# Attention stage of a transformer layer on eight cores: DVE evacuations emitted behind the next square, two broadcast buffers, merges behind the scores, first LayerNorm scaling on ACT

## The edit

- `a_bc` has two halves, by group; the V columns of the second head of a pair are read with one column ahead of them and land on partitions 64 to 127, its sum on row 63. Each fetch and each broadcast becomes two transfers. The queue for the one broadcast buffer (`turn`) goes. The five steps come 2, 5, 6, 8 and 11 turns after the group's end instead of 1, 4, 5, 7 and (at the earliest) 10.
- The DVE's copies of V and the adds of the merges are held in a list and emitted after the next square, or when their PSUM bank is wanted.
- A merge's matmul is emitted behind the scores of a unit and no longer between the matmuls of a chain.
- Weight tiles have six slots while the largest value is sought (three of them in `g_x`), three later; loads come 4 turns after a take instead of 2, stores 4 instead of 2.
- The scaling of the first LayerNorm moves from DVE to ACT, with one more small operation on POOL. The load of the row tile two ahead goes in the output projection.
- The first Q/K weights and the first `a_xT` tile come in halves.

```diff
-        a_bc = at("a_bc", 1024, F32, R3 + 24576)
+        a_bc = at("a_bc", 2 * 512, F32, R3 + 24576)
...
+        held = []
+        def evacuate(bank=None):
+            while held and (bank is None or any(b == bank for b, _ in held)):
+                held.pop(0)[1]()
         def take_bank():
             i = bank_i[0] % 2
+            evacuate(i)
...
-                    yield 1.0 + merge_some(cc)
+                    yield 1.0
...
-                ev = P.op("vector", lambda E: E.tensor_copy(
-                    V4[:, x0:x0 + 8, 0:64], ps.rearrange("p (h d) -> p h d", h=8)),
-                    waits=[tok, k_ones])
-                bank_free[bi] = ev
+                def move():
+                    bank_free[bi] = v_tok[(s, hf, tt)] = P.op("vector", lambda E: E.tensor_copy(
+                        V4[:, x0:x0 + 8, 0:64], ps.rearrange("p (h d) -> p h d", h=8)),
+                        waits=[tok, k_ones])
+                held.append((bi, move))
...
+        def w_slot(k):
+            return k % 6 if k < 64 else k % 3
...
         def w_take(k):
-            for i in range(k, k + 2):
-                w_load(i)
-            after_ticks(2, lambda: w_load(k + 2))
-            return (k % 3) * 1024
+            w_fill(k)
+            after_ticks(4, w_fill)
+            return w_tile(k)
+        def w_fill(upto=None):
+            while w_next[0] < len(w_src) and not w_busy[w_slot(w_next[0])]:
+                if upto is not None and w_next[0] > upto:
+                    return
+                w_load(w_next[0])
+                w_next[0] += 1
...
+            def add():
+                tb = P.op("vector", lambda E: E.scalar_tensor_tensor(
...
-                after_ticks(2, store)
+                stores[i] = store
+                after_ticks(4, store)
...
+            held.append((bi, add))
...
             if n < NT:
+                ta = P.op("scalar", lambda E: E.activation(
+                    x, x, AF.Identity, bias=g_mv[:, q * 4 + 2:q * 4 + 3],
+                    scale=g_mv[:, q * 4 + 3:q * 4 + 4]), waits=[ln_wait.pop(n)])
...
                 x_load(n + 1)
-                x_load(n + 2)
...
             def spread_out():
-                st["d4"] = P.dma("sync", msem("bc"), lambda E: E.dma_start(
-                    out=a_bc[0:64, :], in_=d_rec[b:b + 1, :].broadcast_to([64, 1024])),
-                    waits=[st["d3"], bc_free[0]])
-                after_ticks(3, scale)
+                for hd in range(2):
+                    st[2 + hd] = P.dma("sync", msem(f"bc{hd}{b}"), lambda E, hd=hd: E.dma_start(
+                        out=a_bc[hd * 64:hd * 64 + 64, b * 512:(b + 1) * 512],
+                        in_=d_rec[b:b + 1, hd * 512:(hd + 1) * 512].broadcast_to([64, 512])),
+                        waits=[st["d3"], bc_free[b]])
...
-            after_ticks(1, fetch)
-            after_ticks(4, recip)
-            after_ticks(5, put)
-            after_ticks(7, turn)
+            after_ticks(2, fetch)
+            after_ticks(5, recip)
+            after_ticks(6, put)
+            after_ticks(8, spread_out)
+            after_ticks(11, scale)
...
                 emit_scores(u)
+                merge_some(1.0 - (cols_left - u_cols(u)) / cols_all)
             if 2 <= u <= NU + 1:
                 emit_square(u - 2)
+            evacuate()
             run_due()
```

More of the change, by code:

```diff
@@ L232, in load_wqk, with load_first, part, rows @@
             pr, sl = gp % NP, gp % 2
-            k_wqk[gp] = P.dma("gpsimd", msem(f"wqk{sl}"), lambda E: E.dma_start(
+            k_wqk[(gp, 0)] = k_wqk[(gp, 1)] = P.dma("gpsimd", msem(f"wqk{sl}"), lambda E: E.dma_start(
                 out=a_wqk[:, sl * 2048:(sl + 1) * 2048], in_=d_wqk[pr, :, :]), waits=after)
+        def load_first():
+            def part(which):
+                k_wqk[(0, which)] = P.dma("gpsimd", msem(f"wqkf{which}"), lambda E: E.dma_start(
+                    out=a_wqk[:, which * 1024:(which + 1) * 1024],
+                    in_=d_wqk[0, :, which * 1024:(which + 1) * 1024]))
+            def rows(c):
+                k_xT[(0, 0, c)] = P.dma("gpsimd", msem(f"xTf{c}"), lambda E: E.dma_start(
+                    out=a_xT[:, c * 2048:(c + 1) * 2048], in_=d_xT[0, 0, :, c * 2048:(c + 1) * 2048]))
+            part(0)
+            rows(0)
+            rows(1)
+            part(1)
         def load_wv(s, hf, after=()):
@@ L284, in __init__ @@
                 self.key, self.left, self.gen, self.after = key, cost, gen, after
+                self.done = 0
         def pump(budget):
@@ L296, in pump @@
                     c.left -= 1
+                    c.done += 1
                     budget -= step
@@ L399, in build_program, with w_tile, w_done @@
         w_tok = {}
-        w_free = [None, None, None]
+        w_free = [None] * 6
+        w_busy = [False] * 6
+        w_next = [0]
+        def w_slot(k):
+            return k % 6 if k < 64 else k % 3
+        def w_tile(k):
+            sl = w_slot(k)
+            return a_w[:, sl * 1024:(sl + 1) * 1024] if sl < 3 else g_x[:, (sl - 2) * 1024:(sl - 1) * 1024]
         def w_load(k):
-            if k >= len(w_src) or k in w_tok:
-                return
             src, p0, pn = w_src[k]
-            sl = k % 3
+            sl = w_slot(k)
+            w_busy[sl] = True
             w_tok[k] = P.dma("sync", msem(f"w{sl}"), lambda E: E.dma_start(
-                out=a_w[p0:p0 + pn, sl * 1024:(sl + 1) * 1024], in_=src),
-                waits=[w_free[sl], k_xT[(0, 3)]])
+                out=w_tile(k)[p0:p0 + pn, :], in_=src), waits=[w_free[sl], k_xT[(0, 3, 0)]])
         def w_take(k):
-            for i in range(k, k + 2):
-                w_load(i)
-            after_ticks(2, lambda: w_load(k + 2))
-            return (k % 3) * 1024
+            w_fill(k)
[7 more added lines that the diff above has]
+                w_next[0] += 1
+            assert upto is None or w_next[0] > upto
+        def w_done(k, tok):
+            w_free[w_slot(k)] = tok
+            w_busy[w_slot(k)] = False
         def do_absmax(i):
@@ L419, in do_absmax @@
             am_tok[0] = P.op("vector", lambda E: E.tensor_reduce(
-                g_am[:, i:i + 1], a_w[:, o:o + 1024], AX, ALU.max,
+                g_am[:, i:i + 1], o, AX, ALU.max,
                 apply_absolute_value=True), waits=[w_tok[i]])
-            w_free[i % 3] = am_tok[0]
+            w_done(i, am_tok[0])
         am_tok = [None]
@@ L468, in build_program @@
         wz_tok = {}
-        mg = {"done": 0, "seen": 0, "took": 0, "want": 0, "of": 1}
+        stores = {}
+        mg = {"done": 0, "took": 0, "want": 0}
         def quant_round(i):
@@ L484, in merge_half @@
             i, hf = divmod(m, 2)
-            wt, sl, o = i // 32, i % 2, ((69 + i) % 3) * 1024
+            wt, sl = i // 32, i % 2
             if m == 0:
                 quant_round(0)
-            if hf == 0 and i >= 2:
-                assert i - 2 in wq_st
+            if hf == 0 and i - 2 in stores:
+                stores[i - 2]()
+            evacuate(bank_i[0] % 2)
             bi, ps, free = idle_bank()
@@ L498, in merge_half, with finish @@
                       waits=[lo_tok[0], k_lo[0], k_lo[1], free])
[L499 to L505, removed]
+            z = w_tile(69 + i)[:, hf * 512:(hf + 1) * 512]
+            def add():
+                tb = P.op("vector", lambda E: E.scalar_tensor_tensor(
+                    a_wb[:, sl * 1024 + hf * 512: sl * 1024 + (hf + 1) * 512],
+                    z, MAGIC, ps, ALU.subtract, ALU.add), waits=[tp, wz_tok[i], wb_st[sl]])
+                bank_free[bi] = tb
+                if hf == 1:
+                    finish(tb)
+            def finish(tb):
+                w_done(69 + i, tb)
                 dst = d_wfcb[i // 4, :, (i % 4) * 1024:(i % 4 + 1) * 1024] if wt == 0 else d_wpb[i - 32, :, :]
                 def store():
+                    if stores.pop(i, None) is None:
+                        return
                     wb_st[sl] = P.dma("sync", msem(f"wb{sl}"), lambda E: E.dma_start(
@@ L511, in store, with merge_some @@
                     wq_st[i] = wb_st[sl]
-                after_ticks(2, store)
+                stores[i] = store
+                after_ticks(4, store)
                 quant_round(i + 1)
[L516 to L521, removed]
+            held.append((bi, add))
+        def merge_some(part):
+            if not chains or mg["took"] >= mg["want"] * part:
+                return
+            c = chains[0]
+            if c.key[0] in ("qk", "v") and 1 <= c.done <= 6:
                 mg["took"] += 1
@@ L576, in ln_stats @@
                 waits=[t])
-            ln_wait[n] = P.op("gpsimd", lambda E: E.tensor_tensor(
+            t = P.op("gpsimd", lambda E: E.tensor_tensor(
                 g_mv[:, q * 4 + 3:q * 4 + 4], g_mv[:, q * 4 + 2:q * 4 + 3], g_nh[:, :], ALU.pow),
                 waits=[t, k_nh])
+            if n < NT:
+                t = P.op("gpsimd", lambda E: E.tensor_scalar(
```

(85 more changed lines are left out.)

26 lines of the change are left out of this document (9 added, 17 removed).

## What the kernel has to compute

```python
q, k, v = heads(x @ w_qkv.T)
p = softplus(q @ k.T * 64 ** -0.5) ** 2 * causal
o = (p / (p.sum(-1) + 1e-9)) @ v
x = layernorm(x + o @ w_proj.T + b_proj)
Wq = clip(round(W / s), -128, 127) * s      # s = max|W| / 127, for W_fc and W_proj
h = gelu(x @ Wq_fc.T + b_fc + 2 * (x @ A_fc.T) @ B_fc.T)
x = layernorm(x + h @ Wq_proj.T + b_proj2 + 2 * (h @ A_proj.T) @ B_proj.T)
```

## The kernel as it stood

| | before |
|---|---|
| median of 3 runs | 2143.85 us (2142.18 to 2145.31) |
| the profiled execution's own time, its span | 2140.47 us, 2138.9 us |
| spans of the eight cores | 2126.6 to 2138.9 us |
| PE busy | 1929.6 us (90%) |
| DVE, ACT, POOL busy | 1042.4, 855.0, 448.2 us |
| mean granted TensorE clock | 0.964 to 0.967 of full speed |

### One profiled run, no edit

How to read it: one execution, slowest core, us unless ns; L and a number is a source line. 1 busy time by engine, 2 the same in 40 slices (tenths; PEclk the granted TensorE clock), 3 DMA queues, 4 the chain that set the end, 5 groups by cost and what they waited for, 6 DMA issues and landing times.

```text
span 2138.9 us, 26841 instructions; the slowest of 8 cores (2126.6 to 2138.9 us)
## 1 busy us (share of the span) xinstructions
PE 1929.6 (90%) x8834; PEld 759.0 (35%) x8834; DVE 1042.4 (49%) x1613; ACT 855.0 (40%) x1026; POOL 448.2 (21%) x515
## 2 busy tenths in 40 slices
PE   6897987888987899999867889999999999999998
PEld 2332332222322333322222234444444444444443
DVE  2675887766689777788759731111110101020202
ACT  2464765765422466677533421212222121313130
POOL 1121221221156412222225421111010101010201
PEclk9998998999999999999978999999999999999999
DMA  8656554357466443344485465020202111110101
GB/s 130 149 135 146 155 150 131 100 128 149 122 188 181 131 112 116 114 124 128 125 222 163 133 191 169 30 69 30 70 30 59 40 50 50 50 60 20 60 10 49
DMA packets 118023, 228.35 MB, mean 107 GB/s; under 512 B 59282, under 2 KB 59538, under 8 KB 115186
## 3 DMA queue, kind: packets, MB, share of 16 engines
q1 hardware_dynamic: 109042, 195.03, 30.2%
q0 software_dynamic: 8848, 31.63, 8.7%
HBM read 182.21 MB, written 58.98 MB: 113 GB/s over the span
## 4 chain that ended last, share of the span: by engine, by line
PE 72%; DVE 10%; DMA 8%; issue 6%; POOL 2%; ACT 2%; SPq 0%; DVEq 0%; POOLq 0%; ACTq 0%
PE ps_s L924 20%; PE ps_a L976 10%; PE ps_f L976 10%; PE ps_a L718 8%; PE ps_f L341 8%; PE ps_s L674 6%; PE ps_f L365 5%; DVE a_ph L700 3%; DMA a_bc<-recscr 3%; PE ps_f L616 3%; DVE a_QO L776 2%; DMA recscr<-g_rec 2%; PE ps_f L497 2%; DMA g_den<-a_nd 1%; ACT a_ph L685 1%
## 5 line engine op out<-in xcount | busy, mean ns | idle before, releaser
L685 ACT ACTIVATE a_ph<-ps_s 128x1024 bf16<-128x1024 f32 (+1 forms) x576 | 560.7, 976 | 506.8 <-PE ps_s L674 505.4
L931 ACT ACTIVATE b_h<-ps_s,g_bfc,g_scl 128x512 bf16<-128x512 f32 x256 | 199.1, 778 | 649.1 <-PE ps_s L924 649.1
L924 PE MATMUL ps_s<-b_xT,b_Wfc 128*128 128x512 bf16 x2048 | 444.0, 379 | 0.0
L718 PE MATMUL ps_a<-a_ph,a_V 128*65 128x512 bf16 (+3 forms) x1280 | 354.0, 366 | 94.4 <-DVE a_ph L700 73.5
L700 DVE TENSOR_TENSOR a_ph<-a_ph 128x1024 bf16<-128x1024 bf16 (+1 forms) x576 | 399.9, 719 | 24.9 <-ACT a_ph L685 12.8
L341 PE MATMUL ps_f<-a_xT,a_wqk 128*128 128x512 bf16 x1024 | 307.5, 396 | 35.5 <-DMA a_xT<-xT 16.9
L692 POOL TENSOR_TENSOR a_ph<-a_ph,g_mask 128x256 bf16<-128x256 bf16 x256 | 196.4, 785 | 498.6 <-ACT a_ph L685 497.7
L981 DVE SCALAR_TENSOR_TENSOR g_x<-ps_a,g_scl,g_x 128x512 f32<-128x512 f32 x32 | 24.0, 751 | 566.1 <-PE ps_a L976 566.1
L924 PEld LDWEIGHTS ps_s<-b_xT,b_Wfc 128*128 128x128 bf16 x2048 | 200.4, 98 | 241.6 <-issue 0.2
L674 PE MATMUL ps_s<-a_QO,a_K 64*128 64x512 bf16 (+3 forms) x1280 | 226.3, 367 | 2.6 <-ACT a_QO L351 2.5
L976 PE MATMUL ps_a<-b_Wp,b_h 128*128 128x512 bf16 x1024 | 224.4, 379 | 0.0
(11 more groups left out here) (47 smaller groups left out, 937.1 us busy)
## 6 DMA issues: line engine op xcount, KB each, us to landing
a_w<-wfc SPq DMA_DIRECT2D x64, 512.0 KB, 5.7
a_w<-wpF SPq DMA_DIRECT2D x64, 512.0 KB, 4.5
a_bc<-recscr SPq DMA_DIRECT2D x64, 256.0 KB, 4.4
g_x<-x SPq DMA_DIRECT2D x32, 512.0 KB, 4.0
x1scr<-g_x SPq DMA_DIRECT2D x32, 512.0 KB, 4.0
g_x<-x1scr SPq DMA_DIRECT2D x32, 512.0 KB, 3.2
out<-g_x SPq DMA_DIRECT2D x32, 512.0 KB, 2.6
a_wqk<-wqk POOLq DMA_DIRECT2D x16, 512.0 KB, 7.4
```

The source lines that it names most:

```text
L685: s_read[sl] = P.op("scalar", lambda E: E.activation(dst, src, AF.Softplus, scale=HS ** -0.5), waits=[tok, ph_av[q]])
L718: tok = P.op("tensor", lambda E, c0=c0, n=n, off=off, x0=x0, hd=hd, fin=fin: E.matmul(ps_a[0:65, hd * 512 + c0: hd * 512 + c0 + n], V4[:, ...
L924: tok = P.op("tensor", lambda E, cc=cc, c0=c0: E.matmul(ps, b_Wfc[:, c0:c0 + 128], b_xT[:, (g % 2) * 4096 + cc * 512:(g % 2) * 4096 + (cc ...
L931: h_tok[(g, f)] = P.op("scalar", lambda E: E.activation(b_h[:, f * 512:(f + 1) * 512], ps, AF.Gelu, bias=g_bfc[:, f:f + 1], scale=g_scl[:, ...
```

## A guess before measuring

PE was taken to set the time, with slack only in the attention and DVE limiting the rest. Savings of 40, 18 and 8 us made 66, plus 16 from the clock: 82 us, so 2062 us, range 2018 to 2112.

## Timing with the edit

The kernel needs nearly the same time, 0.47% more.

The changed kernel takes 2154.57 us (median of 6 runs) against 2144.51 us for the kernel before: ratio 1.0047, interval 1.0031 to 1.0062. It is slower by half a per cent. The medians here are over all runs; the ratios leave out runs in which the cores of one die or both ran slowed down, which happens to any kernel now and then. The cores also differ more: their spans run from 2119.3 to 2153.4 us (2126.6 to 2138.9 before), with a mean of 2134.5 us against 2131.3.

A forecast was written before the change was run, and what follows sets the result against it.

The forecast's parts named there:

- a bit over half of the 73.5 us to go: Attention: PE's 73.5 us wait for the square, in 32 stalls, was to lose 40 us through the second broadcast buffer.
- The way named to the other side: Doubled small transfers and deeper weight prefetch lengthen transfers, DVE stalls grow, held adds delay banks: 2170 us; slower given 0.08.
- 18 us in the output projection: Output projection: moving the first scaling from DVE to ACT saves 18 of PE's 26.5 us wait for the add.
- 8 us of small bank waits: Held evacuations and merges placed behind the scores were to save some 8 us of small PSUM bank waits.
- 16 us from the clock: Attention: PE's clock, 0.90 and 0.83 in two stretches, was to come back in part, an estimated 16 us gain.
- the last normalisation: PE's wait for the last normalisation, 19.4 us, was to keep its length: no gain counted.

## Afterwards

### Why the prediction was wrong

The prediction was 2062 us, faster; the kernel took 2154.57 us.

**The main cause: 16,384 more small pieces in the normalisation.** The change fetches the sums of the two heads apart and lays each group's 1024 sums out as 2 x 4 values per partition, so fetch and store go in 256 pieces of 16 bytes each instead of 128 of 32. Put alone into the kernel before, these pieces (with the fetch as two transfers) cost 2.5% (2194.04 us against 2141.22). Taken out of the changed kernel, with the number of transfers kept, they give 2.1% back (2113.32 us). What the rest of the change brings, some 1.6% over the kernel before, was more than eaten by them. The new normalisation itself is no loss: without its small pieces the kernel is at 0.9837 of the time before, with the old normalisation and all else changed at 0.9936 (2128.8 us).

**How the pieces become time, as far as the traces show.** The store's median to landing goes from 1.7 to 3.5 us, and the fetch's from 2.2 to 3.6 us. DVE takes its work in order; it stands at the reciprocal and at the scaling until the transfers land: 66.9 us a core before, 116.7 us after, 89.6 us with the pieces halved. Behind it in the queue stand the square and the copy of the second head's product and sums, which PE needs. The Trainium skill says the same of the queues ("PSUM — Partial Sum Buffer", "Engine vs sequencer instructions": the queues of ScalarE, VectorE and GpSimdE are strict FIFO). The traces agree: the longest stall of PE ahead of the attention-times-V product on the slowest core, 10.7 us, ended with DVE's first instruction after such a wait. SP stands as well: it waits for the store to land for 86.1 us a core before, 163.6 us after and 119.0 us with the pieces halved, and the transfers behind wait with it. What PE loses by the pieces is spread over many names: with the pieces halved its waits fall from 207.0 to 179.3 us a core, and only 11 us of that lie ahead of the attention-times-V product. How much goes by DVE and how much by SP and the other transfers was not separated. With one more turn between the steps DVE's waits fell as far (89.7 us) and the kernel took 2162.94 us, but there the buffers of the copies ran out.

**The step that failed: "a bit over half of the 73.5 us to go".** This was the largest term of the sum, 40 us less waiting of PE for the square, because a second broadcast buffer and later steps were to shorten DVE's stalls. The prediction saw that each transfer becomes two, counted no cost for it in the sum, and left it to the other side. The wait for the square did fall, by 22 us a core (72.6 to 50.4). But the same product then waited for the copy of the second head (11.9 to 30.8 us) and for the reciprocal (5.2 to 9.2 us), both on DVE: 92.0 us before and 92.3 us after in all, with the copies of V. A saving in one name of a wait is no saving while the engine behind it stands as long. With the pieces halved, the sum is 81.1 us (43.0 for the square, 32.5 for the copy, 3.7 and 1.9), so even then only 11 us of the 40 came. The longer wait for the copy does not come from the pieces, then. It comes with the rest of the new normalisation: with the old one and all else changed it is 15.1 us, and the square's is 65.0 us. Which part of it delays the copy stays open.

**The way named to the other side was the one taken, in part.** It said that doubled small transfers and deeper weight loads lengthen the transfers and that DVE's stalls grow by half of 75 us, for 2170 us. On the slowest cores they grew from 75.2 to 137.0 us. It was given too small a chance: a transfer cut into more and smaller pieces was taken to cost nothing, with no row that showed it. The deeper weight loads alone did not make the loss: they stayed in the run with the old normalisation, which took 2128.8 us.

**18 us in the output projection: hardly any of it came.** DVE was relieved as forecast (123.77 to 96.86 us busy of 150), but PE's wait for the add went only from 27.7 to 25.3 us a core. DVE now waits for POOL's bias add (3.4 to 21.3 us), and POOL for the load of the row tile. The change issues this load half a row tile later; with its issue put back, that wait fell to 12.1 us and the kernel took 2162.71 us, slower still. What holds the load is the store of the scaled tile that had its slot: SP, which issues the load, waits for it 14 times from 600 to 750 us (64.4 us in all on one core, 49.4 before, 75.5 with the issue put back). The change also moved that scaling and store half a tile later; no run puts them back alone, so their share is not shown. With the pieces halved, DVE's wait was 15.4 us and PE's 22.9 us.

**8 us of small bank waits: none came.** PE's waits for ACT's copies of K and Q rose from 5.5 to 12.0 us a core, those for DVE's merges and V copies went from 30.1 to 29.4 us.

**16 us from the clock: the sign was wrong.** The mean granted clock fell from 0.965 to 0.962, while PE's waits rose from 195.7 to 207.0 us a core. Span times the missing share is 74 us before and 82 us after, 66 us with the pieces halved. TensorE has two levels, 1.2 and 2.4 GHz, and the lower one appears where PE had stood: on core 3 the 10 us from 1270 us, right after PE had been idle for 7.25 us behind the attention, have a mean granted clock of 0.74 (the column ahead of the last two).

```profile
1270.00:1280.00 10.00, 9.23 (x33) 3.76 (x34) 0.00 (x0) 4.98 (x7) 2.99 (x2) 0.74 1.06 345
```

**A loss that was not foreseen: 12 us behind the attention.** Of these, 7.6 us come from one instruction. The last row tile's scaling, now on ACT, waits 11.23 us for POOL ahead of the FFN's activations, and PE waits 6.1 us a core for those; on DVE the same wait (11.2 us on one core) held up nobody. With this one scaling back on DVE, PE's wait for the activations is gone and the stretch from the last softplus to the end took 921.3 us instead of 928.9 (916.7 before).

**Right:** the last normalisation was counted as no gain, and PE's wait for it went from 17.0 to 14.9 us only.

Left open: whether the fetch's or the store's pieces weigh more (only the store's landing follows their number closely: 1.7 and 2.3 us with the large pieces, 3.5 and 4.0 with the small), and how much of the loss came through other transfers, which also landed later: with the pieces in the kernel before, the weight loads' medians rose from 5.7 and 4.5 to 6.2 and 5.6 us, and DVE's waits for them from 23.1 to 31.5 us, against 43 us for the normalisation's own.

### What to carry to other kernels

When a layout change touches a transfer of a few kilobytes, count its contiguous pieces and not its bytes or its instructions: the same 4 KB in 16-byte pieces instead of 32-byte ones (and the fetch in two transfers) cost the kernel before 53 us. Read a wait of PE by the engine that ends it, summed over names, because a reordering on an in-order engine can rename waits without shortening them. Before moving an instruction from an idle engine to one that feeds PE, look at what it waits for at the end of the stage.

### What was not expected of the hardware

- A store of 4 KB to DRAM in 256 pieces of 16 bytes has a median to landing of 3.5 to 4.0 us on the slowest cores, in 128 pieces of 32 bytes 1.7 to 2.3 us. The Trainium skill ("DMA: Bandwidth & Descriptors", "Bandwidth") calls transfers under 64 KB dominated by their descriptors, beside a table of loads that GpSimd issued. The traces agree in the medians, where the bytes are the same and only the pieces differ; the fastest such stores landed in 1.6 and 1.4 us, nearly alike.
- Each such piece takes about 0.05 to 0.06 us of one DMA engine. Estimate, from the queue's share: 32.4% of 2153.4 us against 29.9% of 2116.8 us, times 16 engines, over 16,384 packets, is 0.063 us; in the kernel before, 32.0% of 2194.1 us against 30.2% of 2138.9 us over 17,408 packets is 0.052 us.
- The pieces add about 2 points to the queue's share, which is a third over the whole span. In the attention the DMA engines were busier: 0.54 to 0.67 of the time in the three stretches shown. The fastest landing hardly moved, so the number of pieces alone does not make up the longer median. That the rest comes from meeting other transfers is likely and was not tested, so whether landing time or a busy stretch of the queue is the limit stays open.
